# Linear attention on Trainium2: variance sum with one tensor operand, row offsets on GpSimd, two 128x1 passes on ScalarE

## The chip, the cores and the metric

The kernel runs on one core of one Trainium2 chip. The metric is the device time of one execution in microseconds (us). TensorE is called PE, VectorE DVE, ScalarE ACT, GpSimd POOL and SyncE SP in the profile.

## The reference

A residual stream x of 4096 tokens with 128 features passes through four gated layers, each an attention and a feed-forward part. All but two stages are untouched here. What matters is the last attention, and the end of the mixture of experts before it:

```python
# end of layer 2's experts, per token
out = jnp.einsum('bse,bsed->bsd', gate_probs, expert_out)   # two experts of eight
out = (out - out.mean(-1)) / jnp.sqrt(out.var(-1) + 1e-5) * ln_g + ln_b
x = x + tanh(g) * out
# layer 3, linear attention: 8 heads of 64
q = layer_norm(layernorm(x) @ Wq, ln_q_g, ln_q_b)
k, v = split(ctx @ Wkv)                     # with one null key and value per head
q = softmax(q, axis=-1) * 8; k = softmax(k, axis=2)
out = q @ (k.T @ v)                          # per head
x = x + tanh(g) * (layer_norm(out, ln_out_g, ln_out_b) @ Wout)
```

## The kernel before, in words

The tokens are 32 tiles of 128 rows, x[128, 32, 128] stays in the core's memory. The phase that the change touches runs one software pipeline for both stages: class `Combine` (called `before` in the code) sums the two experts' rows, normalises them and adds them to x, four tiles (a quad) at a time, and `linear_programs` runs the attention, a tile at a time. Each engine has its own instruction stream, written by hand: a list of small functions, called in a fixed order in `for i in range(-17, NT + 9)`, each for the tile that is due in that pass. Everything is passed on by counting semaphores, and an engine that waits holds all that stands behind the wait in its own stream.

For the combination, in the order in which one quad meets them: ScalarE weights the rows (`scale`, L1476), GpSimd sums them (`total`, L1484), VectorE takes their mean and variance (L1490, L1496), GpSimd adds the epsilon (L1504) and takes the power -0.5 (L1506, `root`), VectorE makes the offset, minus mean times root (L1513, `offset`), ScalarE normalises (L1520, `normal`), GpSimd applies the gain and adds to x (L1531, L1533, `update`), VectorE takes the moments of x (L1539, L1545) and from them epsilon times variance plus epsilon squared (L1552, `x_eps_of`).

For the attention, the query's variance is not taken from the projected row but from a quadratic form: PE makes x times a matrix (`query_forms`, L2258), VectorE multiplies and sums it (L2501), and `query_variance` (L2509) adds the x epsilon of L1552. GpSimd takes the power -0.5 of that and of the output's variance of an earlier tile in one instruction (`roots`, L2148), so it waits for both. VectorE's stream in one pass is: query maximum L2541, the combination's offset (once per quad), query squares L2501, output denominators L2547, query variance L2509, outputs L2554 (the output rows divided by their denominators), key maximum L2484, output moments L2561, keys centred L2491 and L2494, output mean L2567, query offset L2533, output variance L2573, combined L2518, row moments L1490, residual L2581, the moments of x, the router's instructions, denominators L2525, the last moments and L1552. ScalarE's is: copy of the turned keys L2392, query exponents L2420, normalisation L1520, copy of the turned outputs L2406, key exponents L2427 and L2429, copy of the turned queries L2399, values L2413, the two weighting passes L1476 (up to pass 14), copy of the turned x L2385, and the router's passes. PE's is: L2258, outputs L2323, queries L2248, turned keys L2275, keys L2239, turned outputs L2286 (it waits for L2554), keys times values L2309, turned queries L2296 (it waits for ScalarE's L2406), the router's products, output projection L2335, values L2264, turned x L2232 (ScalarE copies it, and the next L2258 waits for the copy). GpSimd's is: query centred L2164, key norm L2156, router prefix and scatters L1066, L2148, `update`, L2182, null values L2173, router's roots, `root`, `total`.

The lines that set the wait of VectorE for GpSimd once per quad:

```python
            query_maximum(i + 2)
            before.offset(dve, quad(i + 12))      # VectorE, waits for GpSimd's root
            ...
            before.root(pool, quad(i + 13))       # GpSimd, late in the pass before
            before.total(pool, quad(i + 17))
```

Of the kernel before, what the change touches and what calls it, by code (L numbers as in the profile page):

```python
# [14 lines left out]
P = 128  # L15
# [1404 lines left out]
class Combine:  # L1420


    def __init__(self, nc, core, ph, r, norm, gate):
        self.nc, self.core, self.r, self.norm, self.gate = nc, core, r, norm, gate
        self.NQ = NT // 4
        self.lnp = ph.sb("lnp", [P, 2, D])
        self.bn, self.moments = ph.sb("bn", [P, 4, 6]), ph.sb("moments", [P, NT, 2])
        self.veps, self.half = ph.sb("veps", [P, 2, 4]), ph.sb("half", [P, 4])
        self.rstd, self.nmr = ph.sb("rstd", [P, NT]), ph.sb("nmr", [P, NT])
        self.xbn, self.x_moments = ph.sb("xbn", [P, 4, 6]), ph.sb("x_moments", [P, NT, 2])  # L1430
        self.eps = ph.sb("eps", [P, NT])
# [66 lines left out]
    def root(self, pool, q):  # L1498
# [4 lines left out]
        pool.wait_ge(s["filled"], 1)  # L1503
        pool.tensor_scalar(self.veps[:, q % 2, :], self.moments[:, at, 1], LN_EPS, None, ALU.add).then_inc(s["veps_ready"], 1)  # L1504
        pool.wait_ge(s["veps_ready"], q + 1)
        pool.tensor_tensor(self.rstd[:, at], self.veps[:, q % 2, :], self.half[:, :], ALU.pow).then_inc(s["root_ready"], 1)  # L1506

    def offset(self, dve, q):
        if not self.is_quad(q):
            return  # L1510
        at = slice(4 * q, 4 * q + 4)
        dve.wait_ge(self.s["root_ready"], q + 1)
        self.nc.vector.scalar_tensor_tensor(out=self.nmr[:, at], in0=self.moments[:, at, 0], scalar=-1.0, in1=self.rstd[:, at],  # L1513
                                            op0=ALU.mult, op1=ALU.mult).then_inc(self.s["nmr_ready"], 1)
# [509 lines left out]
def linear_programs(nc, core, ph, before, gate, wq_dram, wkv_dram, null_kv, lnq_g, lnq_b, lno_g, lno_b, wout_dram, r, wr_dram, cap, route_gate):  # L2024
# [349 lines left out]
    def scalar(act):  # L2374
# [55 lines left out]

        for k in range(EARLY):
            turned_keys(k - 1)
            key_exponents(k)
            values(k)
        for i in range(FIRST, NT + 9):
            k = key_tile(i)
            turned_keys(k - 1)
            query_exponents(i + 1)
# [4 lines left out]
            values(k)  # L2443
            before.scale(act, i + 17)
# [5 lines left out]
    def vector(dve):  # L2450
# [118 lines left out]
        def output_variance(t):  # L2569
            if not is_tile(t):  # L2570
                return
            dve.wait_ge(s["mo_ready"], t + 1)
            V.tensor_scalar(var[:, t + AHEAD, 1:2], mo[:, t, 1:2], LN_EPS, None, ALU.add).then_inc(s["vo_ready"], 1)  # L2573

# [20 lines left out]
        for i in range(FIRST, NT + 9):  # L2595
            k = key_tile(i)
            query_maximum(i + 2)
            before.offset(dve, quad(i + 12))
# [9 lines left out]
            output_variance(i)  # L2608
# [10 lines left out]
            before.x_eps_of(dve, i + 5)  # L2619
# [146 lines left out]
```

## Time and profile before

| | us |
|---|---|
| median of 3 runs | 1692.73 |
| lowest, highest | 1690.84, 1695.65 |
| the profiled execution | 1684.34 |
| its span in the profile | 1682.4 |
| PE busy | 1230.4 (73% of the span) |
| VectorE busy | 968.6 (58%) |
| ScalarE busy | 720.6 (43%) |
| GpSimd busy | 850.2 (51%) |
| mean granted clock of PE | 0.871 of 2.4 GHz |

The profile is of one execution. Its span runs from the first to the last instruction, and the execution took 1.9 us more than that. Every row below is of this execution; in a row of the timeline the start counts from the start of the span, the second number is the duration, and the bracket at the end tells how long the engine was idle before the row and for whom it waited. Busy shares are means over stages with different limits, so a stage has to be read by itself.

### The profile page before, as it was taken

What the parts mean: (1) busy time and instruction counts of PE and PEld (TensorE: products, weight loads), DVE (VectorE), ACT (ScalarE), POOL (GpSimd) and SP (SyncE); (2) the same over time, 40 slices, a digit from 0 to 9 for tenths busy, and PEclk for the clock granted to TensorE, in tenths of its full rate; (3) what the DMA queues carried; (4) which work ended last, traced back from release to release, by engine and by line L of the source; (5) the groups of instructions that cost most, each with busy time, mean ns of one, the idle gap of its engine ahead of it and who ended that gap; (6) DMA issues with size and microseconds to landing.
All of it is one profiled execution on the core that took longest, in us unless ns stands there. A gap on an engine that the chain in (4) does not pass through costs nothing. (4 is left out here: it accounts for less than half of the span.)

```text
span 1682.4 us, 36100 instructions
## 1 busy us (share of the span) xinstructions
PE 1230.4 (73%) x11766; PEld 989.2 (59%) x11766; DVE 968.6 (58%) x2844; ACT 720.6 (43%) x1710; POOL 850.2 (51%) x1105
## 2 busy tenths in 40 slices
PE   3888874918888697654199984787788844999991
PEld 2666653916766474444088873565666633888881
DVE  3887861247999576477322225667778931444444
ACT  2765641416888253452044434444444421222222
POOL 1447564516776134456344445557777762333334
PEclk9998986967999798775599997899999966999996
DMA  5322203624332002011477753000000002222215
GB/s 133 104 93 88 74 14 103 200 74 128 105 111 65 13 2 65 4 40 46 130 198 212 201 150 90 2 1 12 14 15 15 18 28 78 57 81 63 75 37 154
DMA packets 156236, 130.04 MB, mean 77 GB/s; under 512 B 21530, under 2 KB 133932, under 8 KB 156080
## 3 DMA queue, kind: packets, MB, share of 16 engines
q1 hardware_dynamic: 144816, 106.98, 22.4%
q0 software_dynamic: 11264, 21.07, 3.7%
q8 instruction: 88, 1.44, 0.4%
q14 instruction: 68, 0.56, 0.1%
HBM read 89.77 MB, written 40.57 MB: 77 GB/s over the span
## 5 line engine op out<-in xcount | busy, mean ns | idle before, releaser
L1342 POOL DMA_INDIRECT l_rows_out<-l3e_y,l3e_target x80 | 77.6, 970 | 176.9 <-DVE l3e_y L1330 164.7
L1298 ACT ACTIVATE l3e_sT<-l3e_ps_h 128x256 f32<-128x256 f32 x160 | 61.5, 384 | 178.2 <-PE l3e_ps_h L1269 149.9
L1342 POOL DMA_INDIRECT l_rows_out<-l2e_y,l2e_target x80 | 77.8, 972 | 103.7 <-DVE l2e_y L1328 91.5
L1316 DVE TENSOR_TENSOR l3e_hT<-l3e_sT,l3e_ps_h 128x256 f32<-128x256 f32 x160 | 67.4, 421 | 99.1 <-ACT l3e_sT L1298 99.1
L1295 ACT ACTIVATE l2e_hT<-l2e_ps_h,l2e_b 128x256 f32<-128x256 f32 x160 | 69.9, 474 | 107.7 <-PE l2e_ps_h L1264 107.7
L1268 PE MATMUL l3e_ps_h<-l3e_xT,l3e_w 128*128 128x256 f32 x320 | 100.9, 397 | 4.9 <-DVE l3e_xT L1307 0.6
L1269 PE MATMUL l3e_ps_h<-l3e_xT,l3e_w 128*128 128x256 f32 x320 | 96.4, 383 | 0.0
L1066 POOL DMA_INDIRECT l_rows_in<-l2a_rt_rows,l2f_slot x64 | 62.8, 981 | 57.3 <-DVE l2f_slot L1056 40.0
L1278 PE MATMUL l2e_ps_y<-l2e_w,l2e_hT 128*128 128x128 f32 x640 | 78.9, 277 | 0.0
L1278 PE MATMUL l3e_ps_y<-l3e_w,l3e_hT 128*128 128x128 f32 x640 | 78.0, 275 | 0.0
L1264 PE MATMUL l2e_ps_h<-l2e_xT,l2e_w 128*128 128x256 f32 x320 | 77.5, 386 | 0.6 <-DVE l2e_xT L1307 0.6
L347 POOL TENSOR_TENSOR l1a_side<-l1a_side,l1a_neg 128x1024 f32<-128x1024 f32 x32 | 75.8, 2368 | 0.0
L1278 PEld LDWEIGHTS l2e_ps_y<-l2e_w,l2e_hT 128*128 128x128 f32 x640 | 75.4, 193 | 0.1
L1278 PEld LDWEIGHTS l3e_ps_y<-l3e_w,l3e_hT 128*128 128x128 f32 x640 | 74.7, 192 | 0.1
L1066 POOL DMA_INDIRECT l_rows_in<-l3a_rt_rows,l3f_slot x64 | 64.5, 1008 | 19.2 <-issue 17.7
L338 POOL TENSOR_TENSOR l0a_kbd<-l0a_kT,l0a_own 128x512 f32<-128x512 f32 x32 | 34.3, 1071 | 70.6 <-ACT l0a_kT L503 70.3
L1268 PEld LDWEIGHTS l3e_ps_h<-l3e_xT,l3e_w 128*128 128x128 f32 x320 | 53.7, 192 | 27.1 <-DVE l3e_hT L1316 20.0
L1269 PEld LDWEIGHTS l3e_ps_h<-l3e_xT,l3e_w 128*128 128x128 f32 x320 | 61.7, 193 | 8.7
L2164 POOL TENSOR_TENSOR l3a_qc<-l3a_qb,l3a_nmq 128x512 f32<-128x512 f32 x32 | 33.3, 1042 | 64.5 <-ACT l3a_pq L2420 60.1
L1264 PEld LDWEIGHTS l2e_ps_h<-l2e_xT,l2e_w 128*128 128x128 f32 x320 | 58.8, 194 | 7.5 <-issue 1.0
L1307 DVE COPY l2e_xT<-l2e_ps_x 128x256 f32<-128x256 f32 x40 | 17.0, 425 | 75.6 <-PE l2e_ps_x L1254 72.8
L338 POOL TENSOR_TENSOR l1a_kbd<-l1a_kT,l1a_own 128x512 f32<-128x512 f32 x32 | 34.2, 1070 | 47.3 <-ACT l1a_kT L503 47.3
(521 smaller groups left out, 3758.0 us busy)
## 6 DMA issues: line engine op xcount, KB each, us to landing
l2e_w<-in_L_ffn_w SPq DMA_DIRECT2D x80, 256.0 KB
l1a_side<-in_fside_Bx16xSxS SPq DMA_DIRECT2D x32, 512.0 KB, 3.6
l0e_w<-in_L_ffn_w SPq DMA_DIRECT2D x32, 256.0 KB
l_rows_in<-l0a_fill_rows SPq DMA_DIRECT2D x14, 528.0 KB, 2.7
l_rows_out<-l0a_fill_rows SPq DMA_DIRECT2D x12, 512.0 KB, 3.5
l3e_w<-in_L_ffn_W SPq DMA_DIRECT2D x24, 256.0 KB
l2e_rows<-l_rows_in SPq DMA_DIRECT2D x40, 132.0 KB, 3.2
l3e_rows<-l_rows_in SPq DMA_DIRECT2D x40, 132.0 KB, 2.2
```

The costliest lines, as they stand in the source:

```text
L338: pool.tensor_tensor(kbd[:, t % 2, :, :, :], kT[:, :, :].unsqueeze(2).broadcast_to([P, 2, HG, S]), own[:, :].unsqueeze(1).unsqueeze(3).bro ...
L347: pool.tensor_tensor(buf, buf, neg[:, t, :].unsqueeze(1).broadcast_to([P, H16, S]), ALU.add).then_inc(s["side_ready"], 1)
L1066: pool.indirect_dma_start(out=r.rows_in, out_offset=bass.IndirectOffsetOnAxis(ap=r.slot[:, k, t:t + 1], axis=0), in_=self.rows[:, t, k, :] ...
L1264: nc.tensor.matmul(ps_h[f][:, 0:CHUNK], w1[:, k, f * P:(f + 1) * P], xT[:, b, :], start=True, stop=True).then_inc(h_ps, 1)
L1268: nc.tensor.matmul(ps_h[f % 2][:, 0:CHUNK], w1[:, k, f * P:(f + 1) * P], xT[:, b, :], start=True, stop=True)
L1269: nc.tensor.matmul(ps_h[2 + f % 2][:, 0:CHUNK], w3[:, k, f * P:(f + 1) * P], xT[:, b, :], start=True, stop=True).then_inc(h_ps, 1)
L1278: last = nc.tensor.matmul(ps_y[a][:, 0:D], hT[:, b, f, a * P:(a + 1) * P], w2[:, k, f, :], start=(f == 0), stop=(f == FC - 1))
L1295: nc.scalar.activation(hT[:, b, f, :], ps_h[f][:, 0:CHUNK], act_func, **bias).then_inc(h_ready, 1)
L1298: nc.scalar.activation(sT[:, f % 2, :], ps_h[f % 2][:, 0:CHUNK], act_func).then_inc(s_ready, 1)
L1316: nc.vector.tensor_tensor(hT[:, b, f, :], sT[:, f % 2, :], ps_h[2 + f % 2][:, 0:CHUNK], ALU.mult).then_inc(h_ready, 1)
L1342: pool.indirect_dma_start(out=r.rows_out, out_offset=bass.IndirectOffsetOnAxis(ap=target[:, c % 2, a:a + 1], axis=0), in_=y[:, c % 2, a, : ...
L2164: pool.tensor_tensor(qc[:, :, :], qb[:, t % 2, :, :], nmq[:, :].unsqueeze(2).broadcast_to([P, H, HD]), ALU.add).then_inc(s["qc_ready"], 1)
```

## The change

The variance sum L2509 takes the x epsilon as a per-row scalar (`tensor_scalar`) instead of as a second tensor. The combination's offset goes from VectorE to GpSimd, behind the root, as a negated mean and a product. The x epsilon and the output variance go from VectorE to ScalarE, as Identity passes over 128x1: the first behind the copy of the turned keys, the second behind the values. VectorE used to make the x epsilon of tile i + 5 at the end of pass i; ScalarE makes that of tile i + 4 in pass i. Two constants are filled by GpSimd at the start.

```diff
     def prepare(self, pool):
         pool.memset(self.half[:, :], -0.5).then_inc(self.s["filled"], 1)
+        pool.memset(self.eps_squared[:, :], LN_EPS * LN_EPS).then_inc(self.s["filled"], 1)
+        pool.memset(self.eps_once[:, :], LN_EPS).then_inc(self.s["filled"], 1)
...
         pool.tensor_scalar(self.veps[:, q % 2, :], self.moments[:, at, 1], LN_EPS, None, ALU.add).then_inc(s["veps_ready"], 1)
-        pool.wait_ge(s["veps_ready"], q + 1)
+        pool.tensor_scalar(self.gap[:, q % 2, :], self.moments[:, at, 0], -1.0, None, ALU.mult).then_inc(s["veps_ready"], 1)
+        pool.wait_ge(s["veps_ready"], 2 * q + 2)
         pool.tensor_tensor(self.rstd[:, at], self.veps[:, q % 2, :], self.half[:, :], ALU.pow).then_inc(s["root_ready"], 1)
-
-    def offset(self, dve, q):
...
-        dve.wait_ge(self.s["root_ready"], q + 1)
-        self.nc.vector.scalar_tensor_tensor(out=self.nmr[:, at], in0=self.moments[:, at, 0], scalar=-1.0, in1=self.rstd[:, at],
-                                            op0=ALU.mult, op1=ALU.mult).then_inc(self.s["nmr_ready"], 1)
+        pool.wait_ge(s["root_ready"], q + 1)
+        pool.tensor_tensor(self.nmr[:, at], self.gap[:, q % 2, :], self.rstd[:, at], ALU.mult).then_inc(s["nmr_ready"], 1)
...
-    def x_eps_of(self, dve, t):
+    def x_eps_of(self, act, t):
...
-        dve.wait_ge(self.s["x_mom_ready"], t + 1)
-        self.nc.vector.tensor_scalar(self.eps[:, t:t + 1], self.x_moments[:, t, 1:2], LN_EPS, LN_EPS * LN_EPS, ALU.mult, ALU.add
-                                     ).then_inc(self.s["eps_ready"], 1)
+        act.wait_ge(self.s["filled"], 3)
+        act.wait_ge(self.s["x_mom_ready"], t + 1)
+        self.nc.scalar.activation(self.eps[:, t:t + 1], self.x_moments[:, t, 1:2], ACT.Identity, scale=LN_EPS, bias=self.eps_squared[:, :]
+                                  ).then_inc(self.s["eps_ready"], 1)
...
+        def output_variance(t):
...
+            act.wait_ge(s["mo_ready"], t + 1)
+            nc.scalar.activation(var[:, t + AHEAD, 1:2], mo[:, t, 1:2], ACT.Identity, bias=before.eps_once[:, :]).then_inc(s["vo_ready"], 1)
...
             turned_keys(k - 1)
+            before.x_eps_of(act, i + 4)
             query_exponents(i + 1)
...
             values(k)
+            output_variance(i)
             before.scale(act, i + 17)
...
-            V.scalar_tensor_tensor(out=var[:, t, 0:1], in0=qsq[:, t:t + 1], scalar=0.0, in1=before.eps[:, t:t + 1], op0=ALU.max, op1=ALU.add
-                                   ).then_inc(s["ve_ready"], 1)
+            V.tensor_scalar(var[:, t, 0:1], qsq[:, t:t + 1], 0.0, before.eps[:, t:t + 1], ALU.max, ALU.add).then_inc(s["ve_ready"], 1)
...
-            V.tensor_scalar(var[:, t + AHEAD, 1:2], mo[:, t, 1:2], LN_EPS, None, ALU.add).then_inc(s["vo_ready"], 1)
...
             query_maximum(i + 2)
-            before.offset(dve, quad(i + 12))
...
             query_offset(i + 3)
-            output_variance(i)
...
             summed(i - 1)
-            before.x_eps_of(dve, i + 5)
```

## Rows read from the trace of the kernel before

**Rows 1.** Waits by engine, 1100 to 1320 us: total us, times, longest.

```profile
DVE l2c_nmr L1513 <- POOL l2c_rstd L1506: 20.8, 4, 5.7
```

**Rows 2.** Timeline of PE in pass 14: start, duration, work, idle before.

```profile
1197.21 0.49 PE L2258 MATMUL l3a_ps_ym<-l3a_wqq,l3a_xnT 128*128 128x128 f32 x2 [1.31 <-ACT l3a_xnT L2385]
...
1200.55 0.62 PE L2286 MATMUL l3a_ps_t<-ident,l3a_o 128*128 128x128 f32 x4
...
1201.97 0.63 PE L2296 MATMUL l3a_ps_t<-ident,l3a_pq 128*128 128x128 f32 x4 [0.17 <-ACT l3a_oT L2406]
...
1205.77 0.49 PE L2258 MATMUL l3a_ps_ym<-l3a_wqq,l3a_xnT 128*128 128x128 f32 x2 [0.83 <-ACT l3a_xnT L2385]
```

**Rows 3.** Timeline of VectorE in pass 14.

```profile
1198.52 0.85 DVE L2509 SCALAR_TENSOR_TENSOR l3a_var<-l3a_qsq,l2c_eps 128x1 f32<-128x1 f32 x1
1199.29 0.68 DVE L2554 TENSOR_TENSOR l3a_o<-l3a_ps_o,l3a_rq 128x512 f32<-128x512 f32 x1
1200.75 0.69 DVE L2484 TENSOR_REDUCE l3a_nmk<-l3a_ps_kv 128x8 f32<-128x512 f32 x1 [0.78 <-PE l3a_ps_kv L2239]
```

**Rows 4.** Timeline of ScalarE in pass 14.

```profile
1199.85 0.59 ACT L2392 COPY l3a_kS<-l3a_ps_t 128x512 f32<-128x512 f32 x1 [0.70 <-PE l3a_ps_t L2275]
1200.34 0.63 ACT L2420 ACTIVATE l3a_pq<-l3a_qc 128x512 f32<-128x512 f32 x1
...
1203.48 0.29 ACT L2429 ACTIVATE l3a_ek<-l3a_nmk,l3a_nk 128x8 f32<-128x8 f32 x1
1203.67 0.57 ACT L2399 COPY l3a_qT<-l3a_ps_t 128x512 f32<-128x512 f32 x1
```

**Rows 5.** Timeline around the offset of pass 15, one row per engine.

```profile
1210.75 1.04 POOL L1506 TENSOR_TENSOR l2c_rstd<-l2c_veps,l2c_half 128x4 f32<-128x4 f32 x1
...
1211.82 1.22 DVE L1513 SCALAR_TENSOR_TENSOR l2c_nmr<-l2c_moments,l2c_rstd 128x4 f32<-128x4 f32 x1 [5.68 <-POOL l2c_rstd L1506]
...
1213.08 0.49 ACT L1520 ACTIVATE l2c_got<-l2c_got,l2c_nmr,l2c_rstd 128x128 f32<-128x128 f32 x1 [3.55 <-DVE l2c_nmr L1513]
...
1214.19 1.09 PE L2296 MATMUL l3a_ps_t<-ident,l3a_pq 128*128 128x128 f32 x4 [3.84 <-ACT l3a_oT L2406]
```

**Rows 6.** Stretches from L2258 to L2258: length, busy by engine, PE clock, DMA.

```profile
1080.42:1104.42 24.00, 18.50 (x198) 12.90 (x198) 15.18 (x48) 9.31 (x22) 13.09 (x17) 0.79 0.01 2
1104.42:1114.60 10.18, 8.69 (x99) 6.24 (x100) 6.75 (x25) 4.60 (x11) 5.75 (x9) 0.83 0.01 2
1123.16:1146.34 23.18, 17.18 (x211) 12.54 (x211) 18.60 (x66) 9.64 (x23) 14.82 (x23) 0.93 0.01 2
1163.46:1188.65 25.19, 17.38 (x211) 13.12 (x211) 17.82 (x66) 9.74 (x23) 18.64 (x24) 0.93 0.04 12
1188.65:1205.77 17.12, 14.63 (x203) 10.99 (x203) 14.26 (x48) 11.25 (x27) 13.44 (x17) 1.00 0.05 17
1205.77:1231.06 25.29, 18.71 (x211) 14.26 (x211) 17.05 (x61) 8.58 (x19) 18.11 (x23) 0.87 0.04 13
1231.06:1247.03 15.97, 14.63 (x203) 10.99 (x203) 15.07 (x51) 10.18 (x23) 13.42 (x17) 1.00 0.06 20
1247.03:1272.65 25.62, 18.63 (x210) 14.25 (x210) 16.93 (x62) 8.58 (x19) 17.41 (x23) 0.87 0.04 12
1288.63:1310.00 21.37, 17.34 (x211) 12.68 (x211) 19.50 (x63) 7.93 (x17) 17.49 (x24) 0.92 0.06 19
```

**Rows 7.** Groups of GpSimd instructions: count, busy us, mean ns, idle before.

```profile
L905 POOL TENSOR_TENSOR l0a_rt_nmr<-l0a_rt_small,l0a_rt_rstd 128x4 f32<-128x4 f32 x8 | 1.6, 202 | 0.6
```

**Rows 8.** Timeline of ScalarE in the prologue.

```profile
1019.01 0.49 ACT L1520 ACTIVATE l2c_got<-l2c_got,l2c_nmr,l2c_rstd 128x128 f32<-128x128 f32 x1 [3.49 <-DVE l2c_nmr L1513]
```

**Rows 9.** Two source lines of VectorE: count, ns least/median/most, first and last start.

```profile
L1552 DVE TENSOR_SCALAR l2c_eps<-l2c_x_moments x32: 130/136/155, 1028.5 to 1325.8; 128x1 f32<-128x1 f32 x32
...
L2491 DVE TENSOR_SCALAR l3a_nmk<-l3a_nmk,l3a_nnk x32: 206/226/993, 1034.8 to 1340.6; 128x8 f32<-128x8 f32 x32
```

**Rows 10.** Timeline of PE in the quad pass of i = 7.

```profile
1129.68 0.63 PE L2296 MATMUL l3a_ps_t<-ident,l3a_pq 128*128 128x128 f32 x4 [1.94 <-ACT l3a_oT L2406]
```

More of the change, by code:

```diff
@@ L1428, in __init__ @@
         self.veps, self.half = ph.sb("veps", [P, 2, 4]), ph.sb("half", [P, 4])
+        self.gap, self.eps_squared, self.eps_once = ph.sb("gap", [P, 2, 4]), ph.sb("eps_squared", [P, 1]), ph.sb("eps_once", [P, 1])
         self.rstd, self.nmr = ph.sb("rstd", [P, NT]), ph.sb("nmr", [P, NT])
@@ L1502, in root @@
         pool.wait_ge(s["mom_ready"], 4 * q + 4)
-        pool.wait_ge(s["filled"], 1)
+        pool.wait_ge(s["filled"], 3)
         pool.tensor_scalar(self.veps[:, q % 2, :], self.moments[:, at, 1], LN_EPS, None, ALU.add).then_inc(s["veps_ready"], 1)
-        pool.wait_ge(s["veps_ready"], q + 1)
+        pool.tensor_scalar(self.gap[:, q % 2, :], self.moments[:, at, 0], -1.0, None, ALU.mult).then_inc(s["veps_ready"], 1)
+        pool.wait_ge(s["veps_ready"], 2 * q + 2)
         pool.tensor_tensor(self.rstd[:, at], self.veps[:, q % 2, :], self.half[:, :], ALU.pow).then_inc(s["root_ready"], 1)
-    def offset(self, dve, q):
-        if not self.is_quad(q):
-            return
-        at = slice(4 * q, 4 * q + 4)
-        dve.wait_ge(self.s["root_ready"], q + 1)
-        self.nc.vector.scalar_tensor_tensor(out=self.nmr[:, at], in0=self.moments[:, at, 0], scalar=-1.0, in1=self.rstd[:, at],
-                                            op0=ALU.mult, op1=ALU.mult).then_inc(self.s["nmr_ready"], 1)
+        pool.wait_ge(s["root_ready"], q + 1)
+        pool.tensor_tensor(self.nmr[:, at], self.gap[:, q % 2, :], self.rstd[:, at], ALU.mult).then_inc(s["nmr_ready"], 1)
     def normal(self, act, t):
@@ L2429, in key_exponents @@
             nc.scalar.activation(ek[:, I:I + H], nmk[:, :], ACT.Exp, bias=nk[:, :]).then_inc(s["ek_ready"], 1)
+        def output_variance(t):
+            if not is_tile(t):
+                return
+            act.wait_ge(s["mo_ready"], t + 1)
+            nc.scalar.activation(var[:, t + AHEAD, 1:2], mo[:, t, 1:2], ACT.Identity, bias=before.eps_once[:, :]).then_inc(s["vo_ready"], 1)
+        act.wait_ge(before.s["filled"], 3)
         for k in range(EARLY):
@@ L2567, in output_mean @@
             V.bn_aggr(mo[:, t, :], bo[:, :]).then_inc(s["mo_ready"], 1)
[L2569 to L2572, printed above, removed]
-            V.tensor_scalar(var[:, t + AHEAD, 1:2], mo[:, t, 1:2], LN_EPS, None, ALU.add).then_inc(s["vo_ready"], 1)
         def residual(t):
```

## The prediction

> **What bounds the kernel now.** I read the profile in this order. The page's busy shares name no single engine for the whole span, so I asked in which stage the changed lines run: the linear attention loop, from 1012 to about 1372 us of the span, 32 tiles. I number its passes by the loop's i and count a pass from one start of the query form L2258 on PE to the next. In the waits between 1100 and 1320 us VectorE sits 20.8 us, in 4 waits, in front of the row offset L1513 [rows 1]: one stall per quad.
>
> Then a **plain pass** (i = 14) engine by engine. On PE it lasts 8.56 us, and the output transposes L2286 start 3.34 us into it [rows 2]. VectorE's variance sum L2509 takes 0.85 us and the scaling L2554 behind it 0.68 us, but VectorE then waits 0.78 us for the key product [rows 3]: the long L2509 is covered. ScalarE copies the key transposes (L2392) 2.64 us into the pass, after waiting for PE [rows 4]. The passes are held by a ring: PE up to the keys, VectorE's key maximum and centring, ScalarE's passes down to the x copy, PE again.
>
> Last, the **quad pass** (i = 3, 7, 11, 15, 19). VectorE waits 5.68 us for GpSimd's root L1506, then L1513 itself takes 1.22 us on 128x4, ScalarE's L1520 waits for it, and PE waits 3.84 us in front of L2296 [rows 5]. A quad pass and the one behind it (a pair) take 25.19, 25.29 and 25.62 us for i = 11, 15 and 19. At i = 23 no offset is left, everything else of the router is still there, and the pair takes 21.37 us [rows 6]. PE's granted clock over the pairs is 0.79 to 0.93, and 1.00 in the plain passes: part of each quad pass runs at 1.2 GHz instead of 2.4 GHz.
>
> **The change, part by part. First, the offset on GpSimd.** It takes away VectorE's wait and L1513, and adds two small GpSimd instructions per quad (negated mean, product). The nearest row for each is GpSimd's 128x4 product, 0.20 us [rows 7]. It does not take away ScalarE's wait, since L1520 needs root and offset as before. In the trace L1506 starts 13.54 us into pass 14 (1210.75 less 1197.21). The negation puts it 0.23 us later and the later output variance (below) 0.35 us, then 1.04 us for the root [rows 5], 0.20 us for the product and 0.04 us of signalling: the offset is there 15.4 us into the pass, against 15.83 us now (1213.04). What is gained is not an earlier offset but VectorE's work: scaling, keys and centring of pass 15 are done while ScalarE waits. So a pair should come down to what the pair without an offset takes, 21.4 us, plus 0.58 us for every pass that still has the two weighting passes (two plain passes take 17.12 us with them and 15.97 us without [rows 6]). That is 22.6 us at i = 7 and 11 and 21.4 at 15 and 19. Against 23.18, 25.19, 25.29 and 25.62 us [rows 6] this gains 0.6 + 2.6 + 3.9 + 4.2 = **11.3 us**. The pair at i = 3 has no router choice in it: L2296 at 7.4 us, then 3.80 us to the next pass [rows 2] and 0.19 us for the new pass make 11.4, with a plain pass of 9.65 us 21.0 us against 24.00: **3.0 us**. The two offsets of the prologue free L1520 (1019.01 us) 0.8 us earlier each [rows 8]: **1.5 us**. Pass 5 now takes 10.18 us at a clock of 0.83 [rows 6] and would take 9.65: **0.5 us**. Gains: 16.3 us.
>
> **Second, the x epsilon on ScalarE.** It removes 0.14 us of VectorE, which lay in the shadow of the moments: nothing. But it stands behind turned_keys in ScalarE's program and VectorE consumes it in the same pass: query_variance(i + 4) waits for x_eps_of(i + 4), and the scaling L2554 of the outputs is queued behind that wait. In a plain pass: L2392 starts at 2.64 us, the next ScalarE pass 0.49 us later, and a small ScalarE pass (L2429, 128x8) takes 0.29 us [rows 4]; with 0.04 us of signalling the sum may start at 3.45 us, L2554 0.11 us later, done at 4.27 us. It was done at 2.76 us (1199.97), and PE's L2286 wanted it at 3.34: **0.93 us** late, and PE, projection and value product all follow. What is late next is the x copy, by the same amount. Bounds for one pass of 128x1: 0.20 us and 0.48 us (L2429 and the 128x128 normalisation L1520 [rows 4, 5] are the near and the far row); I take 0.29.
>
> **Third, the output variance on ScalarE.** It comes behind the value copy and ahead of the x copy that PE waits for: one issue spacing, 0.19 us (L2429 to L2399 [rows 4]). VectorE's 0.06 us spacing is saved where it has slack: nothing. GpSimd's root waits 0.35 us longer, which is counted above. With 0.03 us regained on PE a plain pass gets 1.09 us longer. Thirteen such passes in which the ring holds (i = 1, 2, 6, 9, 10, 13, 14, 17, 18, 21, 22, 25, 26) lose **14.2 us**. Pass 0 loses 0.6, the pairs at 23 and 27, where VectorE's router choice hides the epsilon, 0.4 and the tail 0.3: 1.3 us. Losses: 15.5 us.
>
> **Fourth, the variance sum with one tensor operand.** The 128x1 tensor_scalar rows never exceed 0.16 us, while a 128x8 tensor_scalar with one tensor beside a pointer reached 0.99 us [rows 9]. So the new form takes between 0.13 and 0.99 us; I take 0.13, the row with its shape, and its gain is nothing, since VectorE stands before it waiting for the epsilon. The Trainium skill (SBUF — State Buffer, "Who interferes with whom") says that a VectorE instruction with two SBUF inputs contends with a GpSimd instruction that reads SBUF, but also that tensor_scalar can enter a two-port mode and then contends too; rows 9 show the second for 128x8 and not for 128x1. By its first half the 0.85 us goes, by its second it may stay; neither moves the sum, by the cover just named.
>
> Sum: 15.5 less 16.3 is **-0.8 us**, if PE holds its clock in every quad pass. That is unlikely in all five. PE's wait in a quad pass shrinks to some 1.75 us; one of 1.94 us at i = 7 [rows 10] stands in a pair at 0.93, while the pairs at 3, 15 and 19 show 0.79 to 0.87 [rows 6]. At i = 15 the clock of 0.87 over 25.29 us means 6.6 us at 1.2 GHz, at most 3.3 us of extra PE time; some 2 us of it would lie under VectorE's wait for GpSimd's busy queue, so I price a fall in a quad pass at 1.4 us (an estimate; 0 to 3.3). For two or three such stretches I add 3 us: +2 us. The sum is made against the profiled execution, 1684.3 us (span 1682.4), which lies 8.4 us under the median of the runs shown; carried over to the median it gives **1694.7 us**.
>
> **Rivals.** A change of 0.3%, 5.1 us, is about what a measurement of this kernel can tell from none.
> - *The clock falls more often* (slower). Every plain pass gets a second PE gap, in front of L2286, and all of them get longer at the same work; pass 5 shows a clock of 0.83 without any offset in it [rows 6]. A fall costs 1.4 us in a quad pass and up to 3.0 us in a plain one (what the pair at i = 3 has over its 21.0 us). With all five quad passes and two plain ones that is 7 + 6 us, less the 3 already counted: **1705 us**. It decides from about two further falls on. For it: the pair at i = 3, which has no router choice in it, shows 0.79 all the same. Against: 1.00 in passes 13 and 14 with a 1.31 us gap. 0.22.
> - *The epsilon is hidden* (faster). If ScalarE had it before VectorE reaches the sum, a plain pass would lose only 0.16 us, and the total would be 13 x 0.93 + 0.6 us lower: **1682 us**. For it: the old sum often ended late too. Against: L2392's wait for PE stands ahead of it in the same pass [rows 4]. 0.20.
> - *The quad stall stays* (slower): ScalarE still waits for the same root, PE for ScalarE, the clock falls as before, and each quad pair gains only 0.8 us. Gains are then 4 + 2 us, losses 15.5: **1702 us**. For it: L1520 waits 3.55 us today [rows 5]. Against: the pair at 23. 0.14.
>
> **How the numbers follow.** My forecast has 0.44, the rivals 0.22, 0.20 and 0.14. Forecast within 0.3%: 0.42, with 0.02 to the faster side. Faster: 0.20 + 0.02 = 0.22; slower: 0.22 + 0.14 = 0.36. The forecast's own range, with the price of the ScalarE pass from 0.20 to 0.48 us (13 x -0.09 to +0.19) and none or five slow stretches, is 1690 to 1701. To leave out no more than 2 in 10 it has to reach half of the faster rival and nearly all of the slower ones: 1683 to 1705.
>
> **What would show it.** In the changed trace: no wait of VectorE for GpSimd's root; a wait of VectorE's variance sum for ScalarE's epsilon of 1 to 2 us in every plain pass; L2286's counterpart 4.2 to 4.3 us into the pass; plain passes of 9.0 us without and 9.6 us with weighting; pairs near 21.4 to 22.6 us. The prediction is wrong if plain passes stay at 8.0 to 8.6 us (the epsilon is hidden), if the pairs stay at 25 us, or if the clock in the plain passes falls under 0.95.

## The result and the profile after

The changed kernel takes **1710.20 us** (median of 9 executions, 1702.24 to 1718.41) against 1693.92 us for the kernel before on the same chip (9 executions, 1684.13 to 1698.48). The ratio is **1.0102, 95% interval 1.0073 to 1.0131**: 1% slower, where no change was forecast and 1705 us was the top of the range. The profiled execution took 1708.59 us (span 1706.9 us, mean granted clock 0.867). That is 24.25 us over the profiled one of before, more than the 16.3 us by which the medians differ: the profiled execution of before (1684.34 us) lies 9.6 us under its median. So lengths that move between executions have to be told from those that don't.

Waits of the changed kernel between 1100 and 1340 us (total, times, longest):

```profile
DVE l3a_var L2517 <- ACT l2c_eps L1551: 45.2, 21, 3.2
...
POOL l3a_root L2147 <- ACT l3a_var L2434: 26.7, 18, 4.6
...
PE l3a_ps_t L2295 <- ACT l3a_oT L2405: 16.6, 18, 3.2
...
DVE l3a_cmb L2525 <- POOL l3a_cms L2155: 9.1, 5, 2.3
ACT l2c_got L1518 <- POOL l2c_nmr L1512: 9.0, 4, 2.7
```

And one of the kernel before, the same that PE has above:

```profile
PE l3a_ps_t L2296 <- ACT l3a_oT L2406: 16.3, 18, 4.2
```

VectorE's wait for the root [rows 1] is gone, and four others stand in its place or have grown. Two belong to the moved passes of ScalarE: VectorE waits for the epsilon (L1551), and GpSimd's root for the output variance (L2434; before, it waited 7.4 us in 6 waits for VectorE's). Two belong to a quad pass: VectorE now waits for GpSimd's key norm (0.6 us before) and ScalarE for the offset (12.6 us before). PE's wait in front of the turned queries is as long in total as it was.

**A plain pass** (i = 14). PE, as in rows 2:

```profile
1216.12 0.49 PE L2257 MATMUL l3a_ps_ym<-l3a_wqq,l3a_xnT 128*128 128x128 f32 x2 [1.50 <-ACT l3a_xnT L2384]
...
1219.46 0.62 PE L2285 MATMUL l3a_ps_t<-ident,l3a_o 128*128 128x128 f32 x4
...
1221.06 0.63 PE L2295 MATMUL l3a_ps_t<-ident,l3a_pq 128*128 128x128 f32 x4 [0.36 <-ACT l3a_oT L2405]
...
1223.06 1.13 PE L2263 MATMUL l3a_ps_kv<-l3a_wkv,ctxT 128*128 128x512 f32 x2 [0.48 <-DVE l3a_kc L2502]
...
1225.80 0.38 PE L2257 MATMUL l3a_ps_ym<-l3a_wqq,l3a_xnT 128*128 128x128 f32 x1 [0.75 <-ACT l3a_xnT L2384]
```

VectorE, as in rows 3:

```profile
1219.65 0.21 DVE L2517 TENSOR_SCALAR l3a_var<-l3a_qsq,l2c_eps 128x1 f32<-128x1 f32 x1 [2.14 <-ACT l2c_eps L1551]
1219.78 0.68 DVE L2561 TENSOR_TENSOR l3a_o<-l3a_ps_o,l3a_rq 128x512 f32<-128x512 f32 x1
1220.38 0.68 DVE L2492 TENSOR_REDUCE l3a_nmk<-l3a_ps_kv 128x8 f32<-128x512 f32 x1
...
1221.58 0.71 DVE L2499 TENSOR_SCALAR l3a_nmk<-l3a_nmk,l3a_nnk 128x8 f32<-128x8 f32 x1
1222.32 0.69 DVE L2502 TENSOR_TENSOR l3a_kc<-l3a_ps_kv,l3a_nmk 128x512 f32<-128x512 f32 x1
```

ScalarE, as in rows 4:

```profile
1218.76 0.58 ACT L2391 COPY l3a_kS<-l3a_ps_t 128x512 f32<-128x512 f32 x1 [0.69 <-PE l3a_ps_t L2274]
1219.24 0.30 ACT L1551 ACTIVATE l2c_eps<-l2c_x_moments,l2c_eps_squared 128x1 f32<-128x1 f32 x1
...
1224.72 0.29 ACT L2434 ACTIVATE l3a_var<-l3a_mo,l2c_eps_once 128x1 f32<-128x1 f32 x1
```

And GpSimd's key norm in the same pass:

```profile
1221.20 1.05 POOL L2155 TENSOR_TENSOR l3a_cms<-l3a_cmb,l3a_rk 128x520 f32<-128x520 f32 x1
```

The pass lasts 9.68 us against 8.56 us. PE's output transposes (L2285) stand 3.34 us into it, just where they stood before: they are not late. The key maximum (L2492) is. It comes 4.26 us into the pass against 3.54 (1200.75 less 1197.21 in rows 2 and 3), since VectorE stands 2.14 us in front of the variance sum and the scaling is queued between them. Then the key offset L2499 takes 0.71 us where its median was 0.23 [rows 9]. It ends at 1222.29, with GpSimd's L2155 (1222.25). So the centring (L2502) is late, 6.20 us into the pass. Before, it stood at 5.00:

```profile
1202.21 0.69 DVE L2494 TENSOR_TENSOR l3a_kc<-l3a_ps_kv,l3a_nmk 128x512 f32<-128x512 f32 x1
```

PE waits 0.48 us for it in front of the value product, and ScalarE's output variance adds an issue spacing.

**The pairs** that have an offset and a router choice in them (i = 7, 11, 15, 19), then the pair at 23 and the passes 13 and 14, to be held against rows 6 (length, busy by engine, PE clock, DMA):

```profile
1134.37:1161.15 26.78, 19.79 (x211) 14.67 (x211) 16.87 (x61) 10.46 (x27) 14.53 (x22) 0.81 0.01 2
1180.51:1206.44 25.93, 19.79 (x211) 14.57 (x211) 17.31 (x61) 10.58 (x27) 18.66 (x26) 0.80 0.03 11
1225.80:1249.11 23.31, 17.33 (x210) 13.16 (x210) 17.12 (x59) 9.31 (x23) 18.09 (x26) 0.93 0.04 11
1267.32:1292.41 25.09, 18.65 (x211) 14.20 (x211) 16.41 (x57) 9.33 (x23) 17.42 (x25) 0.86 0.04 13
1310.62:1329.82 19.20, 15.67 (x211) 11.99 (x211) 16.17 (x56) 8.66 (x21) 15.77 (x21) 1.00 0.05 17
1206.44:1225.80 19.36, 15.34 (x203) 11.13 (x203) 13.97 (x44) 11.78 (x31) 13.83 (x17) 1.00 0.05 17
```

The four take 101.11 us together; they took 99.28 [rows 6]. One by one they differ from before by +3.6, +0.7, -2.0 and -0.5 us. The clock is 0.81, 0.80, 0.93 and 0.86 in them, where it was 0.93, 0.93, 0.87 and 0.87. Quad pass 15, the rows that answer to rows 5:

```profile
1231.63 0.20 POOL L1512 TENSOR_TENSOR l2c_nmr<-l2c_gap,l2c_rstd 128x4 f32<-128x4 f32 x1
...
1231.87 0.49 ACT L1518 ACTIVATE l2c_got<-l2c_got,l2c_nmr,l2c_rstd 128x128 f32<-128x128 f32 x1 [2.13 <-POOL l2c_nmr L1512]
...
1232.98 0.63 PE L2295 MATMUL l3a_ps_t<-ident,l3a_pq 128*128 128x128 f32 x4 [2.60 <-ACT l3a_oT L2405]
...
1234.32 2.06 PE L2334 MATMUL l3a_ps_ym<-l3a_w_out,l3a_oT 128*128 128x128 f32 x8
...
1235.20 0.70 DVE L2525 TENSOR_TENSOR l3a_cmb<-l3a_ps_cm,l3a_nvt 128x520 f32<-128x520 f32 x1 [2.28 <-POOL l3a_cms L2155]
```

ScalarE still waits for the offset, PE 2.60 us for ScalarE (3.84 before), and the projection L2334 takes 2.06 us where the same eight matmuls take 1.06 in pass 14: 1.2 GHz instead of 2.4. VectorE's stall in front of the offset has become one in front of the key norm. This quad pass is 2.3 us shorter than before (13.14 against 15.47 us); quad pass 7 is 2.8 us longer (14.47 against 11.64), for a reason that run e9 shows below.

**Where the 24.25 us are**, forecast beside measured, from one execution each:

| part | forecast | measured |
|---|---|---|
| up to the first query form | -1.5 | +2.47 |
| passes -4 to -1 | 0 | +5.94 |
| pass 0 | +0.6 | -0.19 |
| 13 plain passes | +14.2 | +17.84 |
| pair 3, pass 5 | -3.0, -0.5 | -3.08, -0.50 |
| pairs 7, 11, 15, 19 | -11.3 (+3 for the clock) | +1.83 |
| pair 23 | +0.2 | -2.17 |
| from pass 27 on | +0.5 | +2.11 |

The first line is mostly not the change's: the stage's first weighting pass on ScalarE starts at 1014.3 us against 1010.6, 3.7 us late out of stages that the change doesn't touch, and 1.2 us of it are regained by the first query form. Of the 17.84 us, eleven plain passes have 1.13 us each; pass 1 has 3.24 and pass 6 2.21, with a lower clock in them.

### The profile page after: what moved, and what is told of

Same layout as the page of the kernel before. It is cut to its first block and busy times, and to the rows that moved or that the text cites. A ratio compares the mean times of both kernels' runs of the same rounds, so it can differ in the third digit from the quotient of the medians.

```text
span 1706.9 us, 36142 instructions
## 1 busy us (share of the span) xinstructions
PE 1247.1 (73%) x11766; PEld 1000.5 (59%) x11766; DVE 954.0 (56%) x2772; ACT 730.5 (43%) x1774; POOL 853.8 (50%) x1123
## 3 DMA queue, kind: packets, MB, share of 16 engines
q8 instruction: 88, 1.44, 0.3%
## 5 line engine op out<-in xcount | busy, mean ns | idle before, releaser
L1268 PE MATMUL l3e_ps_h<-l3e_xT,l3e_w 128*128 128x256 f32 x320 | 100.9, 398 | 4.9 <-DVE l3e_xT L1307 0.6
L428 PE MATMUL l0a_ps_t<-ident,l0a_p 128*128 128x128 f32 x256 | 44.7, 304 | 20.2 <-DVE l0a_rt_spot L1043 12.1
```

The lines of the kernel that those rows point to most:

```text
L428: last = nc.tensor.transpose(ps_t[:, j, :], p[:, 2 * j:2 * j + 2, :].rearrange("q a k -> q (a k)"), core.ident[:, :])
L1268: nc.tensor.matmul(ps_h[f % 2][:, 0:CHUNK], w1[:, k, f * P:(f + 1) * P], xT[:, b, :], start=True, stop=True)
```

## The experiments

One quantity serves through all of them: the length of passes by the start of the query form, each from the one profiled execution of a kernel. *Early* is passes -4 to 0, *plain* the sum of the 13 plain passes, *four pairs* those at 7, 11, 15 and 19, *loop* from pass -4 to pass 27.

| kernel | early | plain | 3, 4 | at 7 | at 11 | at 15 | at 19 | four pairs | loop |
|---|---|---|---|---|---|---|---|---|---|
| before | 34.2 | 107.8 | 24.0 | 23.2 | 25.2 | 25.3 | 25.6 | 99.3 | 296.8 |
| changed | 40.0 | 125.6 | 20.9 | 26.8 | 25.9 | 23.3 | 25.1 | 101.1 | 316.5 |
| e1 offset only | 36.3 | 111.5 | 18.3 | 22.2 | 24.4 | 23.9 | 25.2 | 95.7 | 291.7 |
| e2 epsilon only | 39.6 | 128.0 | 21.4 | 25.0 | 24.3 | 24.5 | 25.0 | 98.7 | 319.0 |
| e3 output variance only | 36.6 | 114.9 | 22.2 | 25.9 | 28.5 | 25.4 | 25.8 | 105.6 | 309.6 |
| e4 sum only | 36.4 | 109.4 | 19.7 | 21.6 | 26.4 | 26.7 | 25.4 | 100.1 | 295.7 |
| e5 changed, epsilon first | 37.4 | 116.8 | 23.3 | 26.6 | 27.8 | 24.8 | 25.1 | 104.3 | 313.2 |
| e9 changed, variance back | 38.4 | 127.7 | 20.2 | 21.4 | 25.5 | 22.7 | 24.6 | 94.2 | 311.7 |
| e7 changed, nine columns | 40.0 | 126.4 | 20.9 | 25.7 | 24.0 | 24.6 | 26.6 | 100.9 | 317.6 |
| e6 offset and sum | 36.3 | 109.4 | 18.3 | 22.2 | 24.3 | 23.3 | 25.0 | 94.8 | 288.8 |
| e14 the same again | 36.4 | 109.4 | 18.3 | 24.2 | 25.8 | 23.3 | 25.0 | 98.3 | 292.5 |
| e13 e6, normalisation one place later | 37.4 | 110.8 | 18.0 | 21.0 | 24.2 | 23.7 | 22.0 | 91.0 | 286.7 |
| e10 e6, normalisation late | 40.1 | 122.5 | 21.4 | 22.6 | 24.2 | 22.4 | 22.8 | 92.0 | 306.6 |
| e12 changed, normalisation late | 40.1 | 134.7 | 22.6 | 21.7 | 24.0 | 23.1 | 23.1 | 91.9 | 320.5 |

e6 and e14 are one kernel: its plain passes agree to 0.02 us in sum, its pairs at 7 and 11 differ by 2.0 and 1.5 us. A plain pass is therefore read to a hundredth, a single pair to some 2 us and the sum of the four to some 3.5 us. At 7 the difference is the clock: pass 8 stands at 0.74 in e14 and at 1.00 in e6. Two kernels' loops can't be subtracted either where a profiled execution lies far from the median of its kernel: before's lies 8 to 10 us under it, that of e5 7 us over, e13's 6 us and e10's 12 us over. What a kernel is worth is read from the ratios, which are of medians.

### One part at a time

The offset alone (e1) and the epsilon alone (e2), each put on the kernel before:

```diff
+        pool.tensor_scalar(self.gap[:, q % 2, :], self.moments[:, at, 0], -1.0, None, ALU.mult)...
...
+        pool.tensor_tensor(self.nmr[:, at], self.gap[:, q % 2, :], self.rstd[:, at], ALU.mult)...
...
-            before.offset(dve, quad(i + 12))
```

> Only the combination's row offsets go to GpSimd; epsilon, output variance and variance sum stay as before. Theory E (the late epsilon on ScalarE makes every plain pass about 1.1 us longer, and the offset's move is a gain): 8 to 16 us faster than before, plain passes at 8.56 and 7.98 us, quad pairs 2 to 4 us shorter than before. Rival G (the longer GpSimd stream of the quad pass is what costs): slower than before by 3 to 10 us, with pairs longer than 25.2 us. Rival O (the output variance on ScalarE is what costs): as theory E says here.

Measured: 1686.90 us, ratio **0.9931 (0.9898 to 0.9963)**. Ten of the thirteen plain passes held at 8.56 and 7.98 us. The others took 10.17 (i = 1, clock 0.83), 8.83 and 9.28 us (i = 17 and 18, where VectorE's key offset took 0.77 us and the router's offset L877 1.43 us beside GpSimd's work). The pair at 3 fell by 5.7 us, the four others by 3.6 together, which is the spread of that sum in one kernel. The wait that was VectorE's is ScalarE's and VectorE's in another place:

```profile
PE l3a_ps_t L2292 <- ACT l3a_oT L2402: 14.1, 19, 3.8
DVE l3a_cmb L2514 <- POOL l3a_cms L2152: 13.4, 7, 3.5
ACT l2c_got L1516 <- POOL l2c_nmr L1510: 10.2, 4, 3.5
```

So the offset on GpSimd is worth having, about 0.7%, but the pairs with a router choice show at most a third of the 11.3 us forecast for them.

```diff
             turned_keys(k - 1)
+            before.x_eps_of(act, i + 4)
...
-            before.x_eps_of(dve, i + 5)
```

> Only the x epsilon goes to ScalarE, in the changed kernel's place (behind the turned keys, consumed in the same pass). Theory E: 12 to 22 us slower than before, plain passes about 0.9 us longer (9.5 with weighting, 8.9 without). Rival G: within 3 us of before. Rival O: within 5 us of before.

Measured: 1716.56 us, ratio **1.0091 (1.0061 to 1.0122)**. A plain pass takes 9.50 and 8.94 us, +0.94. Passes 10, 14, 18 and 22 take 10.26 us and pass 26 10.54: the later VectorE stream brings another small instruction beside GpSimd's work. This is the router's offset L877, here at the start of pass 14, and GpSimd's null-value product:

```profile
1218.44 1.45 DVE L877 SCALAR_TENSOR_TENSOR l3a_rt_nmr<-l3a_rt_moments,l3a_rt_rstd 128x4 f32<-128x4 f32 x1
```

```profile
1218.78 1.07 POOL L2177 TENSOR_TENSOR l3a_nvt<-l3a_ek,l3a_nv 128x520 f32<-128x520 f32 x1
```

Both end within 0.04 us of each other. L877 had begun beside the GpSimd instruction before (L2186, 1218.37 to 1218.84), so two in a row held it. ScalarE waits 1.50 us for it, and its key copy starts 3.43 us into the pass instead of 2.65. The epsilon alone costs about what the whole change does.

```diff
+            output_variance(i)          # ScalarE, behind values(k)
...
-            output_variance(i)          # VectorE
```

> Only the output variance goes to ScalarE, behind the values. Theory E: 2 to 7 us slower, one issue spacing of 0.19 us in each of 28 passes, and a later root on GpSimd. Rival O: 12 us slower or more, because GpSimd's root waits for it and the quad passes get longer. Rival G: within 3 us.

Measured: 1704.57 us, ratio **1.0029 (0.9999 to 1.0059)**. Plain passes: +0.18, as the issue spacing says. The pairs at 7 and 11 and the passes around them are longer, though, 105.6 us for the four pairs. ScalarE's output variance stands behind the value copy, which waits for PE; GpSimd's root waits for it, 32.2 us in 11 waits, the longest 5.0. On VectorE, which had it early, that wait was 7.4 us in 6 waits.

```diff
-            V.scalar_tensor_tensor(out=var[:, t, 0:1], in0=qsq[:, t:t + 1], scalar=0.0, in1=before.eps[:, t:t + 1], ...
+            V.tensor_scalar(var[:, t, 0:1], qsq[:, t:t + 1], 0.0, before.eps[:, t:t + 1], ALU.max, ALU.add)...
```

> Only the variance sum takes the epsilon as a per-row scalar. All theories: within 4 us of before, since VectorE waits for the key product right behind it in most passes; the sum itself at 0.2 us or less in all 32 tiles instead of up to 1.46 us. If 128x1 tensor_scalar is still held by GpSimd, some of the 32 take over 0.5 us.

Measured: 1694.61 us, ratio **0.9973 (0.9941 to 1.0005)**: no difference that the interval confirms. The line in its source view (count; ns least, median, most; first and last start):

```profile
L2509 DVE TENSOR_SCALAR l3a_var<-l3a_qsq,l2c_eps x32: 170/206/215, 1037.1 to 1332.9; 128x1 f32<-128x1 f32 x32
```

The old form took up to 1.46 us; the new one never more than 0.22. The hold is gone, and the plain passes show that it was covered.

### Which of the moved passes costs what, in the changed kernel

e5 puts the epsilon ahead of the key copy, so that it no longer stands behind ScalarE's wait for PE:

```diff
-            turned_keys(k - 1)
             before.x_eps_of(act, i + 4)
+            turned_keys(k - 1)
```

> The changed kernel with one call moved: the x epsilon stands ahead of the copy of the turned keys on ScalarE, not behind it. Theory E (VectorE waits for the epsilon behind that copy, and nothing else of the pass costs much): 12 to 20 us faster than the changed kernel, some 1% over to 0.3% under the kernel before; plain passes 8.74 and 8.17 us. Rival P (a 128x1 pass on ScalarE costs wherever it stands): at most 5 us faster than the changed kernel.

Measured: 1699.64 us, ratio **1.0004 (0.9984 to 1.0024)**. One swapped line takes off 1.0%. Plain passes are 8.74 and 8.17 us, as expected, but for i = 1, 2 and 6 (10.66 to 11.62 us, at clocks of 0.74 to 0.84). The waits between 1100 and 1340 us:

```profile
POOL l3a_root L2147 <- ACT l3a_var L2434: 29.1, 10, 4.6
...
DVE l3a_var L2517 <- ACT l2c_eps L1551: 4.7, 5, 1.2
```

The wait for the epsilon fell from 45.2 to 4.7 us. Its **place** behind a copy that waits for PE cost the 1%. The moved pass itself costs nothing in a plain pass, which is as long as in e3, where the epsilon is on VectorE (8.74 us). What it costs over the whole kernel isn't shown: no kernel was run that has all of the change but the epsilon. The wait for the output variance stays.

e9 takes the other one back: the output variance on VectorE again, all else changed.

> The changed kernel with the output variance back on VectorE; epsilon on ScalarE, offsets on GpSimd. Theory E: 3 to 8 us faster than the changed kernel, still slower than before by 5 to 14 us, plain passes 9.5 and 8.9 us. Rival O (output variance behind the values holds GpSimd's root and so the quad passes): 12 us or more faster than the changed kernel, quad pairs back to those of the offset alone.

Measured: 1711.24 us, ratio **1.0073 (1.0049 to 1.0097)**. Plain passes lose 0.18 us to 9.50 and those at 10, 14, 18, 22 and 26 take 10.26, as in e2. The pair at 7 takes 21.4 us, and 25.7 to 26.8 us in the four kernels that have the output variance on ScalarE and the normalisation in its old place (changed, e3, e5, e7); the six with both in their old places take 21.6 to 25.0. How it comes about stands one pass earlier. With its root in pass 6 GpSimd begins the work of the quad. In the changed kernel that root and PE's wait of pass 7 are

```profile
1133.72 0.71 POOL L2147 TENSOR_TENSOR l3a_root<-l3a_var,l3a_half 128x2 f32<-128x2 f32 x1 [2.90 <-ACT l3a_var L2434]
...
1141.51 0.63 PE L2295 MATMUL l3a_ps_t<-ident,l3a_pq 128*128 128x128 f32 x4 [2.55 <-ACT l3a_oT L2405]
```

and in e9 PE's wait is

```profile
1143.06 0.63 PE L2296 MATMUL l3a_ps_t<-ident,l3a_pq 128*128 128x128 f32 x4 [1.51 <-ACT l3a_oT L2406]
```

The root of pass 6 ends 0.06 us after pass 7 begins in the changed kernel, and 0.97 us before it in e9 (1135.99 against 1136.96; it waited 1.68 us for VectorE's output variance). So GpSimd's offset is there 5.99 us into pass 7 instead of 4.95, PE waits 2.55 us instead of 1.51, and pass 7 takes 14.47 us at a clock of 0.76 instead of 10.79 us at 1.00. The same order stands in e7, where pass 6 is at its usual length: the root waits 2.90 us, PE 2.57 us, and pass 7 has a clock of 0.77. The longest waits of the root (4.60 us at the end of pass 7) come behind the slow pass: ScalarE waits 4.52 us for PE's value product first.

The epsilon's theory holds here too: with the output variance back on VectorE the kernel is still 0.7% slower than before.

e7 asks whether the key offset's hold depends on the even count of its eight columns, by giving it a ninth that nothing uses:

```diff
-    nmk0 = ph.sb("nmk0", [P, H])
-    nmk = ph.sb("nmk", [P, H])
+    nmk0 = ph.sb("nmk0", [P, H + 1])
+    nmk = ph.sb("nmk", [P, H + 1])
```

> The changed kernel with the key offset's tensor_scalar (VectorE, 128x8) over 128x9, one column being unused: an odd count. Theory L (that instruction is held by GpSimd's reads in a form for even counts only, 0.5 us in every plain pass of the changed kernel): never over 0.3 us, plain passes 9.2 and 8.6 us, 5 to 10 us faster than the changed kernel. Rival M (it is held for having its pointer and its tensor in the same memory, whatever the count): still 0.7 us in plain passes, no gain.

Measured: 1716.07 us, ratio 1.0109 (1.0083 to 1.0135), plain passes 9.68 and 9.11 us, no shorter. The key offset in all 32 tiles (ns least, median, most):

```profile
L2501 DVE TENSOR_SCALAR l3a_nmk<-l3a_nmk,l3a_nnk x32: 214/714/1255, 1045.9 to 1371.3; 128x9 f32<-128x9 f32 x32
```

In the changed kernel (L2499, 128x8) it is 213/710/1247. An odd count is held just the same. What it would be worth to keep this instruction clear of GpSimd's reads was not tried by itself.

### Versions with the useful parts

e6 keeps the offset and the sum and leaves both passes on VectorE (the diffs of e1 and e4 together). e14 is the same kernel again, run on the chip of e13.

> The kernel before with the offsets on GpSimd and the variance sum with one tensor operand; epsilon and output variance stay on VectorE. Theory E: 10 to 20 us faster than before (0.9931 of the offsets and 0.9973 of the sum add up to 0.990), plain passes 8.56 and 7.98 us. Rival: the two gains cover the same wait and it stays at the 12 us of the offsets alone.

> The same kernel as the earlier one with the offsets on GpSimd and the one-tensor sum alone, timed again on the chip of its successor: 0.6 to 1.1% faster than before.

Measured: 1680.49 us, ratio **0.9917 (0.9885 to 0.9949)**, and again 1686.79 us, ratio **0.9928 (0.9903 to 0.9953)**. It beats both kernels. PE in its quad pass 15:

```profile
1211.06 0.63 PE L2292 MATMUL l3a_ps_t<-ident,l3a_pq 128*128 128x128 f32 x4 [3.15 <-ACT l3a_oT L2402]
...
1212.35 2.06 PE L2331 MATMUL l3a_ps_ym<-l3a_w_out,l3a_oT 128*128 128x128 f32 x8
```

The wait for the offset and the half clock behind it are still there, with no late epsilon to blame. Three kernels move the normalisation in ScalarE's program, out of PE's way. In e10 (on e6) and e12 (on the changed kernel) it stands ahead of the weighting:

```diff
-            before.normal(act, i + 9)
             turned_outputs(i - 1)
...
             values(k)
+            before.normal(act, i + 9)
             before.scale(act, i + 17)
```

> The offsets on GpSimd and the one-tensor sum, and ScalarE's combination pass (the one that waits for root and offset) stands behind the values, so that the copy of the turned outputs, for which PE waits, is no longer queued behind it. Theory Q (that queueing is what leaves PE idle for 3 us in the quad passes and drops its clock, and it kept my gain of the offsets small): quad pairs of i = 11, 15, 19 at 21.4 to 23 us, clock over 0.93 in them, 5 to 12 us faster than the version without this move, 1.2 to 1.7% faster than before. Rival S (GpSimd's own stream sets the quad pass): pairs stay at 23.3 to 25 us, at most 3 us faster.

> The changed kernel with that same move alone. Theory Q: the quad pairs get 2 to 4 us shorter and the kernel 5 to 12 us faster than the changed one, plain passes unchanged at 9.7 and 9.1 us, still at or over the time before. Rival S: no gain, pairs at 23 to 27 us as in the changed kernel.

Measured for e10: 1691.85 us, ratio **0.9992 (0.9967 to 1.0017)**. PE's wait in front of the turned queries is gone and the four pairs take 92.0 us instead of 94.8 and 98.3. But each pass's normalisation now stands in front of the x copy: plain passes at full clock are 8.91 and 8.32 us. Six of the thirteen are 1.6 to 2.0 us longer than that, at clocks of 0.77 to 0.84, and the plain sum is 122.5 us. This execution lies 12 us over the median of its kernel, so six may be more than is usual. PE waits elsewhere:

```profile
1229.88 0.63 PE L2292 MATMUL l3a_ps_t<-ident,l3a_pq 128*128 128x128 f32 x4
...
1235.74 0.46 PE L2254 MATMUL l3a_ps_ym<-l3a_wqq,l3a_xnT 128*128 128x128 f32 x2 [2.48 <-DVE l3a_rt_lg L972]
```

For e12: 1717.32 us, ratio 1.0128 (1.0090 to 1.0165). The four pairs take 91.9 us instead of 101.1, the plain passes 134.7 instead of 125.6: the gain of the pairs is given back in full.

e13 moves it by one place only, directly behind the output copy:

```diff
-            before.normal(act, i + 9)
             turned_outputs(i - 1)
+            before.normal(act, i + 9)
```

> The offsets on GpSimd and the one-tensor sum, with ScalarE's combination pass directly behind the copy of the turned outputs instead of ahead of it: PE no longer waits for it, and it stays out of the stretch between the values and the x copy. Theory Q: plain passes unchanged at 8.56 and 7.98 us, quad pairs 1 to 2.5 us shorter than in the version without the move, 3 to 8 us faster than that version. Rival S (GpSimd's stream and the key norm that VectorE waits for set the quad pass): at most 2 us faster.

Measured: 1682.60 us, ratio **0.9899 (0.9863 to 0.9934)**. Its pairs at 7 and 19:

```profile
1134.28:1155.32 21.04, 17.28 (x211) 13.26 (x211) 17.30 (x61) 9.95 (x23) 14.76 (x23) 0.92 0.01 2
...
1253.22:1275.25 22.03, 17.27 (x211) 12.99 (x211) 17.52 (x61) 8.61 (x19) 17.87 (x25) 0.92 0.05 14
```

The four pairs take 91.0 us, and plain passes stay at 8.52 and 7.95 us, but for i = 1 (10.08) and 25 (9.85). What still holds the pairs is another wait. At the end of quad pass 19 PE waits for the router's logits on VectorE:

```profile
1264.08 0.46 PE L2254 MATMUL l3a_ps_ym<-l3a_wqq,l3a_xnT 128*128 128x128 f32 x2 [2.73 <-DVE l3a_rt_lg L972]
```

VectorE had stood 2.50 us in front of L2513 for GpSimd's key norm, which GpSimd computes behind root and offset. So in this pass, with ScalarE's order mended, GpSimd's stream is what holds next, as rival S has it. e13 has the lowest ratio, 1% under the kernel before. Against e14 on the same chip it is 0.3% lower, but the intervals overlap: that this last step is a gain is likely, not shown.

## Why the prediction was wrong

**The epsilon's price: the size was right, the way was not.** The step said of the scaling that "PE's L2286 wanted it at 3.34". It doesn't: the transposes in pass i take the outputs of the pass before (`turned_outputs(i - 1)`), and they start at 3.34 us into the pass as before. The delay went 0.72 us through the key maximum, queued behind the scaling, and 0.48 us more since the key offset now falls beside GpSimd's key norm: the centring starts 6.20 us into the pass against 5.00. Added to the 0.19 us of the output variance that is 1.39; the pass is 1.12 us longer, so 0.27 us are regained on the way. Of these, 0.25 are regained in front of ScalarE's value copy: it started 0.72 us after the copy of the turned queries, having waited for PE's value product (1204.39 less 1203.67), and starts 0.47 us after it now (1224.24 less 1223.77). Forecast 1.09, measured 1.12: the errors of the path cancel, and that the number agrees is luck. (The prediction's own terms, 3.45 + 0.11 + 0.68, make 4.24 and not 4.27 us.) The plain passes of e2 and e3, 0.94 and 0.18 longer, confirm the split, and e2's pass 13 has key maximum and centring at 4.25 and 6.20 us too.

**The quad pairs: this step failed.** "So a pair should come down to what the pair without an offset takes, 21.4 us" gave 11.3 us for four pairs; the changed kernel shows 1.8 us more there and the offset by itself 3.6 less, where one kernel's two traces lie 3.5 apart. The pair at 23 has no root to wait for. It was the wrong model for a pair in which the root still comes late: ScalarE waits for the offset (2.13 us), PE for ScalarE (2.60 us where 1.75 was forecast), VectorE for the key norm that GpSimd gets to only behind root and offset (2.28 us). The price was worked out for VectorE's stall alone, and VectorE was not what the next pass waited for: e10, e12 and e13 leave the root where it is and take only ScalarE's pass out of PE's way, and their four pairs take 91.0 to 92.0 us, where the seven others with the offset on GpSimd take 94.2 to 104.3. PE's wait came out longer partly through the error above: L2285 is not late, so PE gets through its early work as soon as before and waits the rest. The pair at 3, without a router choice, came out as forecast (20.9 against 21.0 us); the 7.4 us in its sum has no working, and L2295 stands 7.25 us into that pass.

**The clock: its place was right, the amount too small.** "For two or three such stretches I add 3 us" was said of quad passes with a PE wait of some 1.75 us. Waits of 2.6 to 3.2 us are followed by rows at 1.2 GHz in the changed kernel and in e6, while e9's pass 7 with 1.51 us stays at 1.00. From before to the changed kernel PE's busy time in the pair at 7 rises from 17.2 to 19.8 us at the same work, that is 2.6 us in this pair alone.

**The output variance: only half of it was priced.** One issue spacing, 0.19 us in a plain pass, is what e3 and e9 show (0.18). "GpSimd's root waits 0.35 us longer" is not: in pass 6 it waits 2.90 us, and the offset of pass 7 comes 1.04 us later than with the output variance on VectorE (e9), at the price of PE's clock in that pass.

**Early passes, set at nothing.** Passes -4 to -1 have no outputs, so the root waits for the variance sum itself: 8.3 us in 3 waits before 1068 us (4.1 us in 3 in the kernel before), behind an epsilon that is up to 3.1 us late. They cost 5.9 us. About 2 us of that are no part's: passes -4 to 0 take 36.2 to 36.6 us in e1, e3, e4 and e6 alike, against 34.2 in the one trace of before. The same holds of pass 1: it takes 10.1 to 10.2 us in e1, e4, e6 and e14, and 8.57 at full clock in the trace of before, so some 1.6 of its 3.24 us are not the change's.

**The variance sum** was taken at 0.13 us and measures 0.21, never held; its gain of nothing stands. On the rule weighed in the prediction: the Trainium skill (SBUF — State Buffer, "Who interferes with whom") says that VectorE contends with a GpSimd read by two SBUF inputs or by a two-port mode, and that the later one blocks in full. The runs agree with both halves for GpSimd's long products: two operands of 128x1 were held up to 1.46 us, and one operand of 128x8 was held until the product ended in all 168 cases of the 14 traces in which it began beside one with at least 0.25 us left. One operand of 128x1 never was. Which mode these instructions ran in no trace shows. But not every GpSimd instruction with tensor operands holds: beside the root (128x4, 1.04 us) the key offset took 0.21 to 0.23 us in 15 cases of 15. The section makes no such exception; here the measurement decides.

**The rivals.** "The quad stall stays" (1702 us, given 0.14) named what happened: ScalarE still waits for the same root, PE for ScalarE. It lacked the early passes and the second half of the output variance, and the clock, which it left as it was, fell further in pass 7. "The clock falls more often" was nearest in time (1705), but the measured cause in the plain passes is the late epsilon: eleven of thirteen stand at full clock and are 1.1 us longer. Of the plain passes only 1 and 6 show its falls:

```profile
1071.51:1083.32 11.81, 9.95 (x100) 7.20 (x100) 6.60 (x21) 4.97 (x13) 4.22 (x6) 0.76 0.01 1
...
1123.60:1134.37 10.77, 9.64 (x104) 6.89 (x104) 7.04 (x22) 6.99 (x18) 4.22 (x6) 0.84 0.00 0
```

These two stretches of the changed kernel, in the columns of rows 6, show clocks of 0.76 and 0.84; pass 2 stands at 1.00 and 9.68 us. "The epsilon is hidden" is what e5 makes true, and then the kernel is even with before (1.0004), not faster: the quad gain which that rival also counted on was never there.

**What stays open.** The four single parts add up to -0.69 + 0.91 + 0.29 - 0.27 = +0.24% against +1.02% for the whole, each with an interval of some 0.3%. The offset brings 0.7% by itself. Beside a late epsilon or a late output variance less of it is seen (e9 against e2: 0.2%; e5 against e3: 0.25%, both with the sum in). The traces show longer early passes and pairs there; which of them take it was not separated. Nor is it shown why a wait of PE is followed by a fall in one execution of a kernel and not in another (pass 8 in e14 and e6).

## What to carry to other kernels

Before a small pass is moved to another engine, look at what it stands behind there: here 0.3 us of work moved behind a copy that waits for PE cost 1%, and the same pass one line earlier left the plain passes as if it were not there. When a stall is taken from one engine, ask who waits for the same releaser besides, and forecast with their waits, not with a stretch in which the releaser is absent. And follow each operand to the pass that makes it before calling a consumer late.

## What the runs showed of the hardware

- A 128x1 pass of ScalarE with a pointer as bias takes 0.30 us (294 to 298 ns in all 32 cases of the changed kernel); in pass 14 its successor starts 0.20 us after it (1219.24 to 1219.44).
- A VectorE tensor_scalar of 128x8 or 128x9 beside a pointer goes from 0.21 us up to 1.25 us when it begins beside a long GpSimd product (128x512, 128x520), and ends 0.01 to 0.04 us after it; one of 128x1 stays within 0.22 us. A 128x4 scalar_tensor_tensor of two operands went from 0.13 to 1.64 us in e2, through GpSimd instructions in a row.
- GpSimd's small instructions don't hold them: beside the root of 128x4 (1.04 us) or the router's running sums (128x8) the key offset took 0.21 to 0.23 us in all 34 cases.
- Work that is moved in time can cost through other instructions: in e2 L877 was not touched, and its median went from 0.13 to 1.44 us.
